# Six extra matrix products an iteration in the weighted sums of a graph network

## The diff under test

Six products are added to each iteration. Each multiplies two constant 16-bit tiles of 128 rows (128 columns of weights, 256 columns streamed) and writes 256 columns of PSUM that are overwritten or never read. Three stand ahead of the sums, after the wait for a free PSUM bank and before the wait for the weighted one-hot; the two waits change places for that. Three stand ahead of the fold, after the wait for its free bank and before the wait for the staged partial windows.

```diff
+            WARM = 256
...
+                    def keep_busy(bank):
+                        for _ in range(3):
+                            nc.tensor.matmul(bank[:, 256:256 + WARM], part_ids[:, :], cell_ids[:, 0:WARM],
+                                             start=True, stop=True)
+
                     def sums(it, par, k):
+                        pe.wait_ge(s_stage, done(it - 2))
+                        keep_busy(parts_bank[par])
                         pe.wait_ge(s_hot, done(it))
-                        pe.wait_ge(s_stage, done(it - 2))
                         for u in range(U):
...
                     def fold_windows(it, par):
+                        pe.wait_ge(s_staged, done(it - 2))
+                        keep_busy(fold_bank[par])
                         pe.wait_ge(s_stage, done(it))
-                        pe.wait_ge(s_staged, done(it - 2))
                         for u in range(U):
```

## The program it belongs to

```python
xw = x @ W
dinv = jax.lax.rsqrt(deg)
norm = dinv[row] * ew * dinv[col]
agg = jax.ops.segment_sum(norm[:, None] * xw[row], col, num_segments=N)
```

## Where the time went without the edit

| | |
|---|---|
| median of 3 runs | 6989.86 us (6986.54 to 6997.59) |
| profiled execution | 6983.64 us, span 6981.9 us |
| TensorE busy, whole span | 4438.9 us (64%) |
| VectorE busy, whole span | 3894.7 us (56%) |
| granted TensorE clock, whole span | 0.745 of full speed |
| 2400 to 2600 us (first sum): TensorE, VectorE, ScalarE busy | 168.79, 173.58, 114.72 us of 200 |
| 5400 to 5600 us (second sum): TensorE, VectorE, ScalarE busy | 170.40, 174.02, 114.47 us of 200 |
| granted clock in these two stretches | 0.68 and 0.67 |

### Its profile

One profiled execution on the slowest core, in us unless ns is written; L12 is line 12 of the kernel. 1 busy time (PEld: TensorE's weight loads), 2 busy tenths in 40 slices (PEclk: granted clock), 3 DMA queues, 4 the chain that ended last, 5 costly groups with the idle time before them and its releaser, 6 DMA issues. The chain is left out here.

```text
span 6981.9 us, 163981 instructions
## 1 busy us (share of the span) xinstructions
PE 4438.9 (64%) x41016; PEld 3296.3 (47%) x41016; DVE 3894.7 (56%) x17284; ACT 2868.0 (41%) x5415; POOL 3652.2 (52%) x5091
## 2 busy tenths in 40 slices
PE   2111111111111688769999999999957886899997
PEld 2000000000000477656666666666646775688886
DVE  3333333333333788745555455555558888788886
ACT  2222222222222455534333333333335554666664
POOL 2777777777777011247777777777731114111122
PEclk6555555555555666779999999999976665899998
DMA  4656555656565477567777777777847773000001
GB/s 124 168 166 166 165 166 166 168 164 166 166 164 151 149 222 222 168 178 222 219 220 221 219 219 221 220 220 219 222 129 210 222 220 118 6 0 0 0 0 37
DMA packets 1010947, 1117.35 MB, mean 160 GB/s; under 512 B 216892, under 2 KB 749475, under 8 KB 1010440
## 3 DMA queue, kind: packets, MB, share of 16 engines
q1 hardware_dynamic: 652056, 516.07, 24.8%
q0 software_dynamic: 155136, 423.83, 22.7%
q10 hardware_dynamic: 203680, 176.57, 8.8%
HBM read 877.11 MB, written 238.87 MB: 160 GB/s over the span
## 5 line engine op out<-in xcount | busy, mean ns | idle before, releaser
L812 POOL DMA_INDIRECT counts<-tab_p,idx x1616 | 1563.9, 968 | 534.1 <-issue 492.6
L812 POOL DMA_INDIRECT counts<-tab_pr,idx x1616 | 1549.0, 959 | 534.0 <-issue 482.7
L1070 PE MATMUL pz<-tmpb,pieces 96*128 96x64 bf16 x1616 | 150.3, 233 | 1839.2 <-DMA counts<-tab_p,idx 1836.7
L1070 PEld LDWEIGHTS pz<-tmpb,pieces 96*128 96x128 bf16 x1616 | 97.5, 117 | 1926.3 <-issue 1926.3
L893 DVE TENSOR_TENSOR pieces<-counts,pz 128x256 f32<-128x256 f32 x404 | 170.1, 421 | 1288.3 <-PE pz L1070 1288.3
L1414 POOL TENSOR_TENSOR acc<-acc,pieces 128x32 f32 x808 | 199.0, 246 | 1114.1 <-ACT pieces L1291 1011.3
L1132 ACT ACTIVATE pieces<-pieces 96x512 bf16<-96x512 f32 x404 | 254.5, 630 | 1176.5 <-PE pz L1070 1176.2
L887 DVE BATCH_NORM_STATS2 st<-pz 128x6 f32<-128x64 f32 x1616 | 252.1, 218 | 866.0 <-PE pz L1041 860.0
L1471 PE MATMUL pz<-counts,pieces 128*128 128x286 bf16 x4557 | 682.7, 284 | 0.1
L1040 PE MATMUL pz<-wz,pieces 96*128 96x65 f32 x3232 | 662.4, 288 | 0.8 <-ACT pieces L1159 0.8
L1041 PE MATMUL pz<-wv,pieces 128*128 128x65 f32 x3232 | 641.5, 281 | 0.0
(11 more groups left out here) (318 smaller groups left out, 9646.6 us busy)
## 6 DMA issues: line engine op xcount, KB each, us to landing
kept_d<-counts SPq DMA_DIRECT2D x808, 256.0 KB
counts<-kept_d SPq DMA_DIRECT2D x808, 256.0 KB
pieces<-rel_d ACTq DMA_DIRECT2D x808, 192.0 KB
counts<-srcp_d SPq DMA_DIRECT2D x808, 64.0 KB
counts<-tab_p,idx POOLq DMA_INDIRECT x1616
counts<-tab_pr,idx POOLq DMA_INDIRECT x1616
tmpb<-tab_q ACTq DMA_DIRECT2D x808, 12.0 KB
tmpb<-tab_s ACTq DMA_DIRECT2D x404, 16.0 KB
```

The lines of the kernel that those rows point to most:

```text
L812: pool.indirect_dma_start(out=rows[:, par, u, j, 0:width], out_offset=None, in_=table, in_offset=bass.IndirectOffsetOnAxis(ap=idx[:, 2 * h ...
```

## Forecast, written ahead of the run

The prediction took VectorE to set the pace, with TensorE at half clock close behind. A faster clock would save 0.17 us in each of 202 iterations, 35 us, giving 6955 us, between 6918 and 7040.

## Timing with the edit

Change in run time: +0.83%.

The kernel became slower: 7043.83 us (7040.59 to 7053.02) against 6985.78 us (6982.89 to 6997.59), eight runs each, a ratio of 1.0083 with a 95% interval of 1.0072 to 1.0094. The profiled execution took 7054.2 us with a span of 7052.5 us.

The account below looks back on a forecast made before the run.

Parts of the forecast that it names:

- What sets the pace: In the weighted sums VectorE sets the pace, 5.57 us an iteration without waiting for TensorE, with TensorE close behind.
- Where the time can be won: Over both sums, 202 iterations, at most about 63 us of VectorE's wait for looked-up rows, 0.31 us an iteration.
- Where the wait comes from: VectorE's wait for the looked-up rows, 36.1 us in 101 iterations, comes from TensorE at half clock.
- What the clock does: TensorE's granted clock in the sums rises from 0.68 to about 0.85, winning a little over half of VectorE's wait.
- What the products cost: The added products' 1536 columns cost at most 0.93 us at full and 1.52 us at half clock, each iteration.
- Where they hide: TensorE idles 0.94 us of 5.88; products stand outside the gap between lookups and hide only if the clock answers.
- The other side: Lookup gap still drops the clock: at 0.68 products overrun idle time by 0.25 us, 7040 us; chance of slower 0.30.

## Review

### Why the prediction was wrong

It forecast a gain of about 35 us, 6955 us with a range to 7040 us; the kernel took 7043.83 us, 58 us more than before.

The main cause: three of the six products stand in a loop over two iterations that sets the pace of the weighted sums. The sums free the buffers of the kept rows; their loads wait for that; the loads of the source numbers stand behind them on the same queue; ScalarE makes its one-hots from those; the second lookup needs the one-hots; the sums come after it. In the first sum a round of that loop took 11.82 us before, with the sums starting at the second lookup's end. After the change 0.51 us lay between the two, and the round took 12.42 us. With the three products before the sums alone the kernel took 7050.05 us (1.0097 of the kernel before); with the three before the fold alone 6980.92 us (0.9997). With the source numbers loaded an iteration earlier, which cuts the loop, all six together cost 6 us (6917.86 against 6911.50 us).

- What sets the pace. The forecast began with "VectorE sets the pace". In the kernel before it did not: the load loop made an iteration last 5.91 us, and VectorE, which needs 5.57 us, waited for the rest. VectorE took over only when the source numbers were loaded an iteration earlier.
- Where the time can be won. That VectorE's chain of 5.57 us is the floor, and the rest of the 5.88 us its wait for the lookup, held: with the loop cut and no products an iteration took 5.56 us between 2400 and 2600 us and the kernel 6911.50 us, 77 us less; the forecast's ceiling of 63 us was a little low.
- Where the wait comes from. "That wait comes from TensorE at half clock": this step failed. The wait came from the source numbers' loads by way of ScalarE, which waited for them 148.2 us in 400 us of the trace before; ScalarE's wait stands in no step of the forecast. TensorE's clock touched the loop mainly in its second lookup, 1.04 us of 11.82, and a little in the first products of the sums.
- What the clock does. About 0.85 was forecast, and 0.85 came, from 0.68. But with the three before the fold the clock rose to 0.83 just so, and the time did not change (ratio 0.9997, 0.9988 to 1.0007). The Trainium skill, "TensorE: Matmul & The Clock Gate", section "HAM oscillation — how this bites in real kernels", describes how waits between bursts bring the clock down every time round a loop, and counts the loss as time. The trace agrees with the first half (before the change the clock was 1.00 in a microsecond in which TensorE was busy 0.62, and 0.59 in the next); in this loop nearly all of the loss was hidden behind the loads. The forecast read the fall as 0.50 from that next microsecond, for which its row gives 0.59; the trace has 0.50 one microsecond later.
- What the products cost. Six were put at no more than 0.93 us at full and 1.52 us at half clock; two groups of three took 2 x 0.50 = 1.00 and 2 x 0.82 = 1.64 us, a little more. The sizes did not decide it.
- Where they hide. They were set against TensorE's idle time, put at 0.94 us an iteration (31.21 us idle of 200 make 0.92), as one sum. The forecast saw that they do not stand in the gap between the lookups, and counted on a faster clock to make room for them. That failed with the same step: the idle time lies before the lookups, and behind the second lookup there is none, since the sums start at its end. Three products before the second lookup cost 12 us (6996.46 against 6984.05 us), three just after it 66 us.
- The other side. 7040 us was named for it, close to what came, but for another reason: a clock that stays at 0.68. The clock rose, and the time came all the same, so the nearness is luck.

### What to carry to other kernels

Before extra work is put into an engine's idle time, follow the chain through the loads and over more than one iteration. Adding up its parts is no test, since they fill the period whatever sets the pace; ask where there is slack, that is, where a step could start earlier than it does. Extra work costs little where there is slack and counts in full where there is none. A load that needs wait for nothing can still wait, behind another load on its queue. An engine whose wait for a DMA returns in every iteration is a hint and no proof: with the loop cut and no products, ScalarE still waited 106.6 us in 400 for the source numbers. The proof was to cut one link of the chain and to move the extra work in and out of it. A granted clock that rises is no gain unless the products it speeds up are on that chain.

### What the runs showed that was not expected

- More products made TensorE less busy: 156.76 us in 200 with the six, 152.77 us with the three before the fold, 168.79 us without, because the clock went from 0.68 to 0.85 and 0.83 (with the six, 4% fewer iterations also fell into the stretch). With extra products TensorE's clock did rise; the time it gave back was TensorE's alone.
- Order on the queue was worth more than the change itself: 77 us, 1.1%, for the same loads with the same waits, the source numbers one iteration earlier.
- A weighted sum bound by that loop moved 222 GB/s with DMA engines 72% busy; with the loop cut it moved 235 GB/s. So 222 GB/s was not the most that the transfers could reach.
